# Two tiles and a running sum in one reduction on VectorE, and two query buffers in place of four

### What is the reference?

```python
def _L1_gnn_ref(node_matrix, adjacency_matrix, Wks, Wqs, Wvs, Wo):   # N = 4096, 8 heads of 64
    adj = jnp.maximum(adjacency_matrix, jnp.eye(n))
    keys = jnp.einsum('nj,hjk->hnk', node_matrix, Wks)
    queries = jnp.einsum('nj,hjk->hnk', node_matrix, Wqs)
    values = jnp.einsum('nj,hjk->hnk', node_matrix, Wvs)
    atts = jnp.einsum('hqk,hmk->hqm', queries, keys) / key_dim ** 0.5
    atts = atts - 1e+16 * (1.0 - adj)[None, :, :]
    atts = jax.nn.softmax(atts, axis=-1)
    return jnp.einsum('hqm,hmk,hko->qo', atts, values, Wo)

h = jnp.maximum(_layernorm(x), 0.0)
x = x + _L0_gnn_ref(h, adj, ...)        # layer 0, another graph attention
h = jnp.maximum(_layernorm(x), 0.0)
x = x + _L1_gnn_ref(h, adj, ...)        # layer 1: the change is here
```

### What was edited?

The eight own tiles are (4, 6, 11, ...) in place of (4, 5, 11, ...). They get two buffers of their own, and beside these, in one 16 KB stretch, lie two places for the running sum: sum, tile, tile, sum. After every second own tile one `tensor_reduce` adds both tiles and the running sum from one end and writes the sum at the other; the first of a pair of heads adds the two tiles alone. Neighbours of the innermost dimension of that read are 1024 f32 elements (4 KB) apart. The four `prob` buffers now serve the 24 tiles of GpSimd alone. Room is made by keeping the queries in two buffers, loaded in turn.

```diff
+OB = 2
-OWN = (4, 5, 11, 15, 19, 23, 27, 31)
+OWN = (4, 6, 11, 15, 19, 23, 27, 31)
...
-        qs = [part(wide, at * KB, 2 * KB, FP16).rearrange("p (s n) -> p s n", s=2) for at in (92, 94, 84, 86)]
+        qs = [part(work, at * KB, 2 * KB, FP16).rearrange("p (s n) -> p s n", s=2) for at in (20, 22)]
-        own_sum = part(work, 20 * KB, 4 * KB, F32).rearrange("p (h n) -> p h n", h=2)
+        own = part(wide, 80 * KB, 16 * KB, F32).rearrange("p (b n) -> p b n", b=OB + 2)
+        own_sums = [own[:, b, :].rearrange("p (h n) -> p h n", h=2) for b in (OB + 1, 0)]
+        own_sum = own_sums[(len(OWN) // OB - 1) % 2]
...
+        def buffer_of(k):
+            if k % NT in OWN:
+                return own[:, 1 + place(k) % OB, :].rearrange("p (h n) -> p h n", h=2)
+            return prob[:, place(k) % PB, :, :]
...
             def load_q(qb, r):
-                sp.wait_ge(s_ready, STEPS * qb + NT * (r + 1))
+                sp.wait_ge(s_ready, STEPS * (qb + 1) + NT * (r - 1))
...
+            sp.wait_ge(d_v, 2 + NT)
+            load_q(0, 0)
+            load_q(0, 1)
...
             def add_own(qb, r, kt):
-                n, k, pair = OWN.index(kt), r * NT + kt, PAIRS * qb + r
-                if n == 0:
+                n, pair = OWN.index(kt), PAIRS * qb + r
+                if n % OB < OB - 1:
                     return
-                dve.wait_ge(p_masked, STEPS * (qb + 1) + k + 1)
-                if n == 1:
+                dve.wait_ge(p_masked, STEPS * (qb + 1) + r * NT + kt + 1)
+                if n < OB:
                     dve.wait_ge(den_done, pair + 1)
-                    nc.vector.tensor_tensor(own_sum, prob[:, (r * NT + OWN[0]) % PB, :, :], prob[:, k % PB, :, :],
-                                            ALU.add).then_inc(own_added, 1)
                 else:
-                    dve.wait_ge(own_added, OWN_ADDS * (pair + 1) + n - 1)
-                    nc.vector.tensor_tensor(own_sum, own_sum, prob[:, k % PB, :, :], ALU.add).then_inc(own_added, 1)
+                    dve.wait_ge(own_added, OWN_ADDS * (pair + 1) + n // OB)
+                back = n // OB % 2
+                source, target = (own[:, 1:OB + 2, :], own[:, 0, :]) if back else (own[:, 0:OB + 1, :], own[:, OB + 1, :])
+                tiles = own[:, 1:OB + 1, :] if n < OB else source
+                nc.vector.tensor_reduce(target, tiles.rearrange("p b n -> p n b"), AX.X, ALU.add).then_inc(own_added, 1)
...
-                    dve.wait_ge(pv_done, STEPS * qb + k + 1)
-                    before, used = (k - PB) // NT, (k - PB) % NT
-                    if used in OWN:
-                        dve.wait_ge(own_added, OWN_ADDS * (PAIRS * qb + before + 1) + added(used))
+                    if kt in OWN:
+                        used = tile_at(OWN, place(k) - OB)
+                        dve.wait_ge(own_added, OWN_ADDS * (PAIRS * qb + 1) + place(k) // OB)
                     else:
-                        dve.wait_ge(pool_added, POOL_ADDS * (PAIRS * qb + before + 1) + added(used))
-                    nc.vector.tensor_tensor(prob[:, k % PB, :, :].rearrange("p h (t n) -> p h t n", t=TB),
+                        used = tile_at(SHARED, place(k) - PB)
+                        dve.wait_ge(pool_added, POOL_ADDS * (PAIRS * qb + used // NT + 1) + max(SHARED.index(used % NT), 1))
+                    if used >= 0 or not first:
+                        dve.wait_ge(pv_done, PB + STEPS * qb + used + 1)
+                    nc.vector.tensor_tensor(buffer_of(k).rearrange("p h (t n) -> p h t n", t=TB),
```

More of the change, by code:

```diff
@@ L217, in graph_layers, with place, tile_at @@
         STEPS = PAIRS * NT
-        POOL_ADDS, OWN_ADDS = len(SHARED) - 1, len(OWN) - 1
-        def added(kt):
-            return max((OWN if kt in OWN else SHARED).index(kt), 1)
+        POOL_ADDS, OWN_ADDS = len(SHARED) - 1, len(OWN) // OB
+        def place(k):
+            tiles = OWN if k % NT in OWN else SHARED
+            return k // NT * len(tiles) + tiles.index(k % NT)
+        def tile_at(tiles, place):
+            return place // len(tiles) * NT + tiles[place % len(tiles)]
+        def buffer_of(k):
+            if k % NT in OWN:
+                return own[:, 1 + place(k) % OB, :].rearrange("p (h n) -> p h n", h=2)
+            return prob[:, place(k) % PB, :, :]
+        assert len(SHARED) * PAIRS % PB == 0 and len(OWN) % OB == 0
         JOIN, SUM_UP, INVERT, DIVIDE, HIGH, LOW = 1, 3, (6, 8, 10, 13), 14, 16, 17
@@ L362, in load_q @@
             def load_q(qb, r):
-                sp.wait_ge(s_ready, STEPS * qb + NT * (r + 1))
+                sp.wait_ge(s_ready, STEPS * (qb + 1) + NT * (r - 1))
                 settled(sp)
-                sp.dma_start(qs[r].rearrange("p s n -> p (s n)"),
+                sp.dma_start(qs[r % 2].rearrange("p s n -> p (s n)"),
                              q_dram[bass.ds(qb, 1), r, :, :].rearrange("o p n -> (o p) n")).then_inc(q_in[r], 16)
@@ L377, in _ @@
                     store_q(g, r)
-            for r in range(2):
-                sp.wait_ge(q_out[r], 16 * 2)
-                load_q(0, r)
             for r in range(PAIRS):
@@ L424, in _ @@
                 sp.sem_inc(out_stored[b], 16)
+            load_q(0, 2)
+            load_q(0, 3)
             with sp.Fori(1, NB) as qb:
-                load_block(qb)
+                load_q(qb, 0)
+                for c in range(CH):
+                    load_mask(qb, c)
+                load_q(qb, 1)
                 finish_block(qb - 1)
+                load_q(qb, 2)
+                load_q(qb, 3)
             finish_block(NB - 1)
@@ L477, in _ @@
                             pool.wait_ge(sums_joined, pair + 1)
-                            nc.gpsimd.tensor_tensor(pool_sum, prob[:, (r * NT + SHARED[0]) % PB, :, :], prob[:, k % PB, :, :],
+                            nc.gpsimd.tensor_tensor(pool_sum, buffer_of(r * NT + SHARED[0]), buffer_of(k),
                                                     ALU.add).then_inc(pool_added, 1)
@@ L481, in _ @@
                             pool.wait_ge(pool_added, POOL_ADDS * (pair + 1) + n - 1)
-                            nc.gpsimd.tensor_tensor(pool_sum, pool_sum, prob[:, k % PB, :, :], ALU.add).then_inc(pool_added, 1)
+                            nc.gpsimd.tensor_tensor(pool_sum, pool_sum, buffer_of(k), ALU.add).then_inc(pool_added, 1)
         @block.scalar
@@ L1188, in scores @@
                         last = nc.tensor.matmul(score[buf][:, e, :], keys[rows, ks, r, kt * P:(kt + 1) * P],
-                                                qs[r][rows, s, :], start=n == 0, stop=n == 2)
+                                                qs[r % 2][rows, s, :], start=n == 0, stop=n == 2)
                 last.then_inc(s_ready, 1)
@@ L1206, in values @@
                                             nodes[:, kt, (2 * r + e) * HD:(2 * r + e + 1) * HD],
-                                            prob[:, k % PB, e, :], start=kt == 0, stop=kt == NT - 1)
+                                            buffer_of(k)[:, e, :], start=kt == 0, stop=kt == NT - 1)
                 last.then_inc(pv_done, 1)
```

### What did one profiled run look like?

The page is one execution under the profiler, slowest core; times in us unless marked ns, Lnnn a source line. Parts: engine busy times, 40 slices in busy tenths (PEclk is TensorE's granted clock), DMA queues, the critical chain, the costliest instruction groups (busy, mean ns, idle before and its releaser), DMA issues.

```text
span 3175.0 us, 49528 instructions
## 1 busy us (share of the span) xinstructions
PE 2821.5 (89%) x16576; PEld 1007.8 (32%) x16576; DVE 2329.6 (73%) x2377; ACT 1502.1 (47%) x1440; POOL 1997.1 (63%) x818
## 2 busy tenths in 40 slices
PE   7879999998998888988898898898889889888887
PEld 3435555554443222222222222222222222222222
DVE  7873333333444799888888888878888888888886
ACT  3442222222222555565555555555555655555553
POOL 0200000001222899989989979988998998998896
PEclk9989999998999999999999999999999999999998
DMA  7235555541001000100100100010010010001000
GB/s 202 83 105 189 191 191 199 199 144 70 30 37 67 4 4 17 41 11 11 32 24 4 41 24 4 17 39 13 5 37 24 4 41 24 4 17 38 14 1 20
DMA packets 95141, 176.53 MB, mean 56 GB/s; under 512 B 27728, under 2 KB 44112, under 8 KB 93904
## 3 DMA queue, kind: packets, MB, share of 16 engines
q1 hardware_dynamic: 94928, 173.83, 16.3%
HBM read 127.14 MB, written 46.66 MB: 55 GB/s over the span
## 4 chain that ended last, share of the span: by engine, by line
PE 41%; issue 37%; POOL 12%; DVE 6%; ACT 3%; DMA 1%; POOLq 1%; SPq 0%; DVEq 0%; ACTq 0%
PE score L1096 14%; POOL work L482 11%; PE bank L1205 7%; PE score L1153 5%; PE score L1188 5%; DVE work L1004 3%; PE score L1141 3%; PE score L1195 3%; ACT score L644 2%; PE bank L1077 1%; PE score L1077 1%; PE score L1062 1%; POOL work L478 1%; DVE nodes L800 1%; POOLq L475 1%
## 5 line engine op out<-in xcount | busy, mean ns | idle before, releaser
L482 POOL TENSOR_TENSOR work<-work 128x1024 f32<-128x1024 f32 x704 | 1836.2, 2608 | 135.1 <-DVE work L1004 82.9
L644 ACT ACTIVATE score<-score,small 128x1024 f32<-128x1024 f32 x1024 | 1181.1, 1175 | 875.6 <-PE score L1188 871.0
L1004 DVE TENSOR_TENSOR work<-score,wide 128x1024 f32<-128x1024 f32 x1024 | 1217.5, 1215 | 253.0 <-POOL work L482 120.9
L1205 PE MATMUL bank<-work,nodes 128*64 128x512 f32 x4096 | 1023.0, 615 | 23.2 <-DVE work L1004 23.1
L1188 PE MATMUL score<-wide 64*128 64x512 f16 x6144 | 799.9, 381 | 243.4 <-DVE work L1004 240.0
L464 POOL TENSOR_TENSOR wide<-wide 128x512 bf16 (+1 forms) x64 | 66.4, 1039 | 782.0 <-issue 588.3
L1188 PEld LDWEIGHTS score<-wide 64*128 64x128 f16 x6144 | 239.9, 94 | 975.2 <-issue 406.5
L1096 PE MATMUL score<-wide,work 128*128 128x512 f16 x2048 | 490.4, 380 | 22.9 <-issue 15.4
L1205 PEld LDWEIGHTS bank<-work,nodes 128*64 128x64 f32 x4096 | 240.7, 137 | 561.5 <-issue 334.3
L957 DVE TENSOR_TENSOR work<-work 128x1024 f32<-128x1024 f32 x192 | 385.5, 2008 | 6.6
L731 DVE TENSOR_SCALAR work<-work 128x1024 bf16<-128x1024 f32 x128 | 88.1, 693 | 285.5 <-DMA work<-in_adj_dram 198.0
(11 more groups left out here) (105 smaller groups left out, 1395.3 us busy)
## 6 DMA issues: line engine op xcount, KB each, us to landing
work<-in_adj_dram SPq DMA_DIRECT2D x128, 512.0 KB, 6.1
adjt_dram<-work SPq DMA_DIRECT2D x32, 512.0 KB, 2.7
wide<-adjt_dram SPq DMA_DIRECT2D x32, 512.0 KB, 4.5
nodes<-in_x_dram SPq DMA_DIRECT2D x8, 1024.0 KB, 13.5
work<-in_x_dram SPq DMA_DIRECT2D x32, 256.0 KB, 2.7
x_dram<-nodes SPq DMA_DIRECT2D x32, 256.0 KB, 2.0
q_dram<-wide SPq DMA_DIRECT2D x32, 256.0 KB, 2.0
wide<-q_dram SPq DMA_DIRECT2D x32, 256.0 KB, 2.6
```

The lines of the kernel that those rows point to most:

```text
L482: nc.gpsimd.tensor_tensor(pool_sum, pool_sum, prob[:, k % PB, :, :], ALU.add).then_inc(pool_added, 1)
L644: nc.scalar.activation(sc, sc, ACT.Exp, bias=neg_shift, scale=alpha).then_inc(s_exp, 1)
L1004: nc.vector.tensor_tensor(prob[:, k % PB, :, :].rearrange("p h (t n) -> p h t n", t=TB), score[at % SB][:, :, :].rearrange("p h (t n) -> p ...
L1205: last = nc.tensor.matmul(bank[6][e * HD:(e + 1) * HD, :], nodes[:, kt, (2 * r + e) * HD:(2 * r + e + 1) * HD], prob[:, k % PB, e, :], sta ...
```

### How long did it take before?

| | |
|---|---|
| time, median of 3 runs | 3171.56 us (3170.04 to 3174.8) |
| profiled execution, its time and its span | 3176.75 us, 3175.0 us |
| TensorE (PE) busy | 2821.5 us, 89% |
| VectorE (DVE) busy | 2329.6 us, 73% |
| ScalarE (ACT) busy | 1502.1 us, 47% |
| GpSimd (POOL) busy | 1997.1 us, 63% |
| granted TensorE clock, mean | 0.979 |

### What did the forecast say?

VectorE's long instructions between masks were taken to stall TensorE in attention: 18.5 us a pair against 9.3, less hidden outputs and GpSimd's 1.5 us, +7 us times 32, +225 us; with 5 us for queries, 3171.6 + 230, about 3400 us, range 3125 to 3450.

### Faster or slower?

The kernel now needs 3.4% more time.

The changed kernel took 3280.8 us (median of 4 runs, 3270.1 to 3283.3) against 3170.8 us before: 1.034 times as long, 95% interval 1.0314 to 1.0366, or 110 us slower. The profiled execution took 3270.1 us, its span is 3268.4 us.

The account below looks back on a forecast made before the run.

Parts of the forecast that it names:

- Every long VectorE instruction costs TensorE its length less 0.6 us: Attention: VectorE is in order and TensorE has three score buffers, so a 2.34 us addition between masks loses 1.76 us.
- Reading neighbours 4 KB apart costs about 1.8 ns an element: VectorE's new reductions: at the rate of a small spread-out reduction they last 5.7 us (3072 elements) and 3.8 us (2048).
- the forecast's own formula: Attention stalls a pair of heads, each instruction's length less 0.6 us: 3 x 5.1 + 3.2 = 18.5 us in place of 9.3.
- Reductions, with one source, no longer slow GpSimd: Attention: one-source reductions should stop slowing GpSimd's sums; with six buffers instead of four, relief gives back about 1.5 us a pair.
- The first block's queries come later, about 5 us once: Start of attention: the queries of the first block are loaded later, adding about 5 us once.

### Why was the prediction wrong?

The forecast was 3400 us with a range of 3125 to 3450 us, 3280.8 us was measured. The direction and the stage were right. The size was off by a factor of two, 229 us forecast and 110 us measured, and that the direction came right was luck: two steps failed, with opposite signs. The reductions were priced at 5.7 and 3.8 us and took 3.68 and 2.32 us, which takes nearly the whole forecast loss away; and the clock of TensorE, which stood in the sum at nothing, made most of the loss that was measured.

The main cause of the measured outcome: VectorE's four long reductions between two masks, three of 3.68 us and one of 2.32 us a pair of heads, hold TensorE's score buffers in one piece, TensorE stands still for 2 to 2.8 us, and after most such gaps it runs at the lower of its two clock levels for a few us: eight value matmuls took up to 3.63 us in place of 1.94 at a granted clock of 0.50. The granted clock of the attention fell from 0.99 to 0.94, and TensorE was busy 72 us longer with the same matmuls, in a profiled execution that was 93 us longer. Shown by four runs: with the same reductions cut in halves and a mask put between them the kernel took 3146.6 us at a clock of 1.00; with the same halves back to back 3290.6 us at 0.94; with useless matmuls put into the gaps behind two of the three reductions of 3.68 us 3226.8 us, 54 us faster than the change; with as many of them elsewhere 3284.5 us.

Point by point:

- "Every long VectorE instruction costs TensorE its length less 0.6 us": right in kind. Behind reductions of 3.68 us the timelines show gaps of 2.2 us (30 of 72) or 2.5 to 2.8 us (30 of 72) and 12 times one under 1 us or none, behind those of 2.32 us gaps of 1.95 us. So 0.4 to 1.5 us is absorbed, and more in a few places.
- "Reading neighbours 4 KB apart costs about 1.8 ns an element": the term of the sum that was mis-sized. It was taken from one reduction of 256 elements, a maximum over runs of 32 that lie 32 bytes apart, that lasted 0.61 us. The large ones took 3.68 us for 3072 elements and 2.32 us for 2048; the contiguous reduction of 2048 elements had taken 2.28 us. Forecast were 5.7 and 3.8 us. The Trainium skill ("SBUF — State Buffer", Door 1: The DMA port swizzle) says that each access that crosses to another 16-byte line pays a penalty; here every read crosses, and the reduction over pairs took 0.04 us more than the contiguous one of 2048 elements, that over three some 0.3 us more than the contiguous rate of 1.04 ns an element would give (an estimate). The measurement decides.
- With 3.68 and 2.32 us in the forecast's own formula, stalls are 3 x 3.1 + 1.7 = 11.0 us a pair in place of 9.3, less 1.5 us for GpSimd: no change worth naming. The measured waits for masks say the same, 8.8 us a pair against 8.1. This formula alone would have given about 3180 us and would have been wrong too.
- Left out of the sum: the clock. Means of 0.94 and 0.99 with levels at 1 and one half mean that about 11% of the time was spent at the lower level and 1% before, 7.9 us and 0.9 us of a pair. Half of it, where TensorE works throughout, is 3.9 and 0.4 us: up to 3.5 us more a pair. A pair grew by 3.1 to 3.4 us, of which 0.7 us are waits for masks, so some 2.4 to 2.7 us, 77 to 86 us in all, are the clock's; TensorE's longer busy time, 72 us, says nearly the same. This share is an estimate by subtraction. The two runs with halves differ by 4.5 us a pair, 1.5 us of it waits, and so give 3.0 us for the clock (2.7 us by TensorE's busy time).
- "Reductions, with one source, no longer slow GpSimd": right. Its additions went from 2.61 to 2.36 us, and VectorE's wait of 4.4 us a pair for it vanished. This relief and three fewer interruptions fit with stalls that hardly grew although each got longer; their shares were not measured.
- "The first block's queries come later, about 5 us once": TensorE's first score matmul of the attention starts at 1022.9 us in place of 1017.5 us.

### What carries over to other kernels?

When small interruptions of the engine that feeds TensorE are gathered into fewer and longer ones, look beside their sum at the single gaps. Here idle time that came in gaps of 1.0 to 1.9 us cost its own length (no slow matmuls after 184 of them, in the kernel before and the one with a mask between the halves), while of the gaps of 2 us or more in the changed kernel 45 of 63 were followed by matmuls at the lower clock. Cutting a long instruction in two and letting one mask pass between the halves cost VectorE 0.14 us each time and gained 134 us. Read the granted clock in hundredths over the stage, since a row of tenths shows 0.99 and 0.94 alike, and do not price a large strided instruction by a single small one.

### What did the runs show of the hardware that was not expected?

- The granted clock came down after gaps of TensorE of 2 to 2.8 us, in 45 of 63 cases, and after 10 of 28 gaps of 1 to 2 us in the changed kernel; in the kernel with a mask between the halves none of 93 gaps of 1 to 2 us had slow matmuls behind it. The gap's own length does not decide it alone: in the changed kernel matmuls were slow after all 31 gaps of 2.2 us, but after 8 of 18 gaps of 2.8 us. What else does is open.
- In a reduction over runs of two elements 4 KB apart each further element costs 1.05 ns (2.319 us for 2048, 1.239 us for 1024). Over runs of three it costs 1.15 ns (3.676 us for 3072, 1.909 us for 1536). Why a run of three costs more is open, and so is why the small reduction of 256 elements took 0.61 us.
- GpSimd's additions took 2.36 us beside VectorE's reductions and 2.58 to 2.61 us beside its additions, which read both sources from SBUF.
